# Second attention of a four-part model: row moves spread over three engines, another order of TensorE's work, and the row maxima sent by ScalarE

## The edit

The row moves of the first two head pairs, which SyncE issued apart from the high queries, are spread: SyncE keeps the keys' high parts, GpSimd issues all low parts, and ScalarE, which already issued the high queries, does so after its chunks 3 and 7 instead of 1 and 3. SyncE then issues pairs 2 to 7 and loads the output weights last; ScalarE splits those weights in step 20 instead of 4 (there are 80 steps with scores). The four DMAs with a task's maxima are issued by ScalarE right behind its eviction, not by SyncE. The first three units of scores wait only for the projection chunks that lay in their own banks. In each step TensorE issues the scores for the maxima before the value product.

```diff
@@ -1449,6 +1449,7 @@
         qk_mm, qk_hi_out, qk_lo_out = ak.sem("qk_mm"), ak.sem("qk_hi_out"), ak.sem("qk_lo_out")
         pair_in = [ak.sem(f"pair_in{i}") for i in range(HB // 2)]
         early_in = [ak.sem(f"early_in{i}") for i in range(2)]
+        first_lows_in = [[ak.sem(f"lows_in{half}{i}") for i in range(2)] for half in range(2)]
         v_mm, v_out = ak.sem("v_mm"), ak.sem("v_out")
         max_mm, max_out = ak.sem("max_mm"), ak.sem("max_out")
         least, high, parts_set = ak.sem("least"), ak.sem("high"), ak.sem("parts_set")
@@ -1475,24 +1476,13 @@
                 for r in range(2):
                     sp.dma_start(f32(kst[64 * r + KM:64 * r + KS, :, :]),
                                  two_ones[:, :].unsqueeze(1).broadcast_to([2, HB // 2, N])).then_inc(ones_in, 16)
-                sp.dma_start(wp_raw[:, :, :], w_proj).then_inc(wp_in, 16)
-                sp.dma_start(out_bias[:, :], b_proj.broadcast_to([P, E])).then_inc(wp_in, 16)
-
-                def first_group(half, landed):
+                def first_keys(half, landed):
                     cols = slice(half * C, (half + 1) * C)
-                    sp.wait_ge(qk_lo_out, 2 * half + 1)
-                    for p in range(2):
-                        for r in range(2):
-                            row_move(sp, p, r, qst, 1, q_lo[0], cols, landed[p])
                     sp.wait_ge(qk_hi_out, 2 * half + 2)
                     for p in range(2):
                         for r in range(2):
                             for k in range(2):
                                 row_move(sp, p, r, kst, k, f32(k_hi[0]), cols, landed[p])
-                    sp.wait_ge(qk_lo_out, 2 * half + 2)
-                    for p in range(2):
-                        for r in range(2):
-                            row_move(sp, p, r, kst, 2, k_lo[0], cols, landed[p])
 
                 def pair(p):
                     c = p // 4
@@ -1503,26 +1493,12 @@
                         for k, piece in enumerate((f32(k_hi[c]), f32(k_hi[c]), k_lo[c])):
                             row_move(sp, p, r, kst, k, piece, slice(0, N), pair_in[p])
 
-                def fold_in(k):
-                    g, c = TASKS[k]
-                    sp.wait_ge(parts_out, k + 1)
-                    for i in range(GH):
-                        r = i % 2
-                        sp.dma_start(f32(qst[64 * r + KM:64 * r + KS, 2 * g + i // 2, c * C:(c + 1) * C]),
-                                     rows_m[k % 2][2 * i:2 * i + 2, :]).then_inc(folded[k], 16)
-
-                first_group(0, early_in)
-                first_group(1, pair_in)
-                pair(2)
-                fold_in(0)
-                pair(3)
-                pair(4)
-                pair(5)
-                fold_in(1)
-                pair(6)
-                pair(7)
-                for k in range(2, 8):
-                    fold_in(k)
+                first_keys(0, early_in)
+                first_keys(1, pair_in)
+                for p in range(2, HB // 2):
+                    pair(p)
+                sp.dma_start(wp_raw[:, :, :], w_proj).then_inc(wp_in, 16)
+                sp.dma_start(out_bias[:, :], b_proj.broadcast_to([P, E])).then_inc(wp_in, 16)
 
             @block.gpsimd
             def _(pool):
@@ -1550,6 +1526,19 @@
                                             pattern=[[0, where.shape[1]], [1, P]], channel_multiplier=-1)\
                         .then_inc(st_cut, 1)
 
+                def first_lows(half, landed):
+                    cols = slice(half * C, (half + 1) * C)
+                    pool.wait_ge(qk_lo_out, 2 * half + 1)
+                    for p in range(2):
+                        for r in range(2):
+                            row_move(pool, p, r, qst, 1, q_lo[0], cols, landed[p])
+                    pool.wait_ge(qk_lo_out, 2 * half + 2)
+                    for p in range(2):
+                        for r in range(2):
+                            row_move(pool, p, r, kst, 2, k_lo[0], cols, landed[p])
+
+                for half in range(2):
+                    first_lows(half, first_lows_in[half])
                 split_max(0)
                 for s in range(NU):
                     if masked_key(s):
@@ -1579,16 +1568,21 @@
                     act.wait_ge(qk_mm, n + 1)
                     nc.scalar.activation(hi[:, half * C:(half + 1) * C], slot[n // 2 % 3][:, n % 2, :], ACT.Identity,
                                          bias=w.bias[:, col:col + 1]).then_inc(qk_hi_out, 1)
-                    if n == 1:
+                    if n == 3:
                         first_queries(0, early_in)
-                    if n == 3:
-                        first_queries(1, pair_in)
+                first_queries(1, pair_in)
 
                 def fold_out(k):
                     act.wait_ge(parts_mm, k + 1)
                     if k >= 2:
                         act.wait_ge(folded[k - 2], 16 * GH)
                     nc.scalar.activation(rows_m[k % 2][:, :], mix_ps[0:2 * GH, :], ACT.Copy).then_inc(parts_out, 1)
+                    g, c = TASKS[k]
+                    act.wait_ge(parts_out, k + 1)
+                    for i in range(GH):
+                        r = i % 2
+                        act.dma_start(f32(qst[64 * r + KM:64 * r + KS, 2 * g + i // 2, c * C:(c + 1) * C]),
+                                      rows_m[k % 2][2 * i:2 * i + 2, :]).then_inc(folded[k], 16)
 
                 def exp_of(s):
                     k, kb, pairs, w = KEYS[s]
@@ -1609,7 +1603,7 @@
                 for s in range(STEPS):
                     if s < NU:
                         exp_of(s)
-                    if s == 4:
+                    if s == NU // 4:
                         act.wait_ge(wp_in, 32)
                         nc.scalar.activation(wp_hi[:, :, :], wp_raw[:, :, :], ACT.Copy).then_inc(wp_hi_set, 1)
                     if s in fold_step:
@@ -1700,7 +1694,7 @@
 
                     was = before[unit]
                     if was is None:
-                        pe.wait_ge(qk_lo_out, 8)
+                        pe.wait_ge(qk_lo_out, 4 + 2 * turn.index(unit))
                     elif was[0] == "max":
                         pe.wait_ge(max_out, was[1] + 1)
                     else:
@@ -1711,7 +1705,11 @@
                     width = c1 - c0
                     if k < 5 and i == END[k] - len(max_units(TASKS[k][1])):
                         for pair in range(2):
-                            pe.wait_ge(early_in[pair] if k == 0 else pair_in[2 * TASKS[k][0] + pair], 16 * 12)
+                            if k < 2:
+                                pe.wait_ge((early_in, pair_in)[k][pair], 16 * 8)
+                                pe.wait_ge(first_lows_in[k][pair], 16 * 4)
+                            else:
+                                pe.wait_ge(pair_in[2 * TASKS[k][0] + pair], 16 * 12)
                     slot_free(("max", i))
                     for j, pair in enumerate(pairs):
                         p = 2 * TASKS[k][0] + pair
@@ -1803,11 +1801,10 @@
                 for s in range(STEPS):
                     if s < NU:
                         scores_t(s)
+                        for i in beside(s):
+                            max_scores(i)
                     if s in pv_step:
                         times_v(*pv_step[s])
-                    if s < NU:
-                        for i in beside(s):
-                            max_scores(i)
                     if s in fold_step:
                         fold(fold_step[s], outs)
                         folds += 1
```

## The computation

```python
def _L0_attn_b_ref(x, w_attn, b_attn, w_proj, b_proj):
    B, T, E = x.shape            # 1, 1024, 256
    H = N_HEAD                   # 16
    hd = E // H                  # 16
    qkv = x @ w_attn + b_attn
    q, k, v = jnp.split(qkv, 3, axis=-1)
    ...                          # each to (B, H, T, hd)
    q = _apply_rope(q, cos, sin)     # angle depends on the head index
    k = _apply_rope(k, cos, sin)
    scores = jnp.einsum('bhtd,bhsd->bhts', q, k)
    causal = jnp.tril(jnp.ones((T, T), dtype=bool))
    scores = jnp.where(causal[None, None], scores, jnp.float32(-jnp.inf))
    attn = jax.nn.softmax(scores, axis=-1) * E ** (-0.5)
    o = jnp.einsum('bhts,bhsd->bhtd', attn, v)
    o = o.transpose(0, 2, 1, 3).reshape(B, T, E)
    return o @ w_proj + b_proj

x = x + attn_a(layernorm(x))
x = x + ffn(layernorm(x))
x = x + _L0_attn_b_ref(_layernorm(x, axis=-1), ...)
x = x + ffn(layernorm(x))
```

## The kernel as it stood

| What | Value |
|---|---|
| median of 3 runs | 1219.17 us (1216.72 to 1220.47) |
| profiled execution, its own time | 1209.56 us |
| its span | 1207.8 us |
| TensorE busy over the span | 1074.0 us (89%) |
| VectorE, ScalarE, GpSimd busy | 846.2, 627.4, 359.1 us |
| TensorE busy and granted clock, 885 to 890 us | 1.40 of 5 us, 0.99 |
| 890 to 895 us | 1.53 of 5 us, 0.50 |
| 895 to 900 us | 5.00 of 5 us, 0.50 |
| 900 to 910 us | 9.05 of 10 us, 0.82 |
| 930 to 940 us | 3.41 of 10 us, 0.50 |
| 1000 to 1010 us | 8.98 of 10 us, 1.00 |

### Profiler output for the unedited kernel

The page is one execution under the profiler, slowest core; times in us unless marked ns, Lnnn a source line. Parts: engine busy times, 40 slices in busy tenths (PEclk is TensorE's granted clock), DMA queues, the critical chain, the costliest instruction groups (busy, mean ns, idle before and its releaser), DMA issues. The chain is left out here.

```text
span 1207.8 us, 22897 instructions
## 1 busy us (share of the span) xinstructions
PE 1074.0 (89%) x7488; PEld 887.0 (73%) x7488; DVE 846.2 (70%) x1878; ACT 627.4 (52%) x1152; POOL 359.1 (30%) x361
## 2 busy tenths in 40 slices
PE   4899999999999999999999957899376889767995
PEld 4799999999999999999999957555363333366553
DVE  5578777877877787787787764676647575365675
ACT  3566656655655665666566523365112567622661
POOL 4333313312432331342233222633101122325231
PEclk9899999999999999999999986899776899968998
DMA  7900000000000000000000018232235300064234
GB/s 211 188 19 14 4 11 14 13 0 13 13 0 13 13 13 0 13 13 0 0 0 1 1 58 286 85 96 75 77 83 95 54 2 2 2 266 109 76 92 131
DMA packets 38740, 65.18 MB, mean 54 GB/s; under 512 B 6358, under 2 KB 29750, under 8 KB 37526
## 3 DMA queue, kind: packets, MB, share of 16 engines
q1 hardware_dynamic: 34326, 53.36, 16.6%
q0 software_dynamic: 3840, 10.51, 2.5%
q10 hardware_dynamic: 512, 0.53, 0.2%
HBM read 39.95 MB, written 17.87 MB: 48 GB/s over the span
## 5 line engine op out<-in xcount | busy, mean ns | idle before, releaser
L448 ACT ACTIVATE a_pt_hi<-a_t_ps 128x512 fp32r<-128x512 f32 x256 | 139.3, 596 | 108.0 <-PE a_t_ps L649 107.6
L525 DVE TENSOR_REDUCE a_neg_max<-a_s_ps 128x1 f32<-128x1024 f32 x128 | 156.1, 1219 | 37.4 <-PE a_s_ps L175 37.1
L533 DVE TENSOR_TENSOR a_pt_lo<-a_t_ps,a_pt_hi 128x512 fp32r<-128x512 f32 x256 | 164.1, 682 | 8.0 <-ACT a_pt_hi L448 1.0
L173 PE MATMUL a_pv_ps<-a_pt_hi,a_v_hi 128*128 128x256 f32 x512 | 154.6, 302 | 1.0 <-DVE a_ot_lo L539 1.0
L502 DVE CUSTOM_DVE_ANT_0 a_junk<-a_qkv 128x128 f32<-128x128 f32 x256 | 99.0, 387 | 78.7 <-ACT a_qkv L412 72.5
L339 POOL TENSOR_TENSOR a_rrms<-a_msq,a_minus_half 128x8 f32<-128x8 f32 x32 | 52.5, 1640 | 333.4 <-DVE a_msq L509 333.4
L436 ACT ACTIVATE a_probs<-a_s_ps,a_neg_max 128x1024 f32<-128x1024 f32 x128 | 143.6, 1122 | 4.1 <-DVE a_neg_max L525 4.1
L175 PE MATMUL a_pv_ps<-a_pt_hi,a_v_lo 128*128 128x256 f32 x512 | 144.3, 282 | 0.0
L174 PE MATMUL a_pv_ps<-a_pt_lo,a_v_hi 128*128 128x256 f32 x512 | 144.1, 281 | 0.0
L412 ACT ACTIVATE a_qkv<-a_mm_ps 128x384 f32<-128x384 f32 x124 | 61.0, 492 | 154.8 <-PE a_mm_ps L175 154.8
L649 PE MATMUL a_t_ps<-m_ident,a_probs 128*128 128x128 f32 x1024 | 133.0, 272 | 0.1
(11 more groups left out here) (257 smaller groups left out, 2393.6 us busy)
## 6 DMA issues: line engine op xcount, KB each, us to landing
moe_w_sb<-in_w SPq DMA_DIRECT2D x8, 1408.0 KB, 11.6
sorted_rows_moe<-a_blank SPq DMA_DIRECT2D x8, 771.0 KB
moe_xg<-sorted_rows_moe SPq DMA_DIRECT2D x48, 128.5 KB, 2.1
a_w_raw<-in_w_qkv SPq DMA_DIRECT2D x16, 384.0 KB, 3.0
moe_w_sb<-in_w2a SPq DMA_DIRECT2D x2, 2048.0 KB, 23.6
moe_rows<-results SPq DMA_DIRECT2D x16, 256.0 KB, 4.9
a_wo_raw<-in_w_o SPq DMA_DIRECT2D x1, 2048.0 KB
moe_w_sb<-in_w2b SPq DMA_DIRECT2D x2, 768.0 KB, 24.1
```

The source lines that it names most:

```text
L173: nc.tensor.matmul(out, w_hi, x_hi, start=start, stop=False, **kw)
L448: nc.scalar.activation(pt_hi[J % 2][:, 4 * a:4 * a + 4, (t % 2) * P:(t % 2 + 1) * P], t_ps[a][:, :, :], ACT.Copy).then_inc(p_hi_out, 1)
L525: nc.vector.tensor_reduce(neg_max[:, q:q + 1], s_ps[q][:, :], AX.X, ALU.max, negate=True).then_inc(s_max, 1)
L533: nc.vector.tensor_tensor(pt_lo[t // 2 % 2][where], t_ps[a][:, :, :], f32(pt_hi[t // 2 % 2][where]), ALU.subtract).then_inc(p_lo_out, 1)
```

## A guess before measuring

Two gaps of TensorE were taken to bound the stage where the change acts. The terms 4 + 2 + 5 + 2 - 5 gave 8 us gained, from 1219.2 to about 1211 us, with a range of 1202 to 1219.

## On the chip

The kernel now needs 0.97% more time.

| | before | after |
|---|---|---|
| median, us (8 runs each) | 1216.68 | 1227.53 |
| lowest to highest, us | 1214.44 to 1220.47 | 1225.39 to 1239.50 |
| ratio to before, with its 95% interval | 1 | 1.0097 (1.0073 to 1.0122) |
| profiled execution: span, us | 1207.8 | 1224.9 |

The kernel became 11 us slower by the medians. The two profiled executions lie 17.1 us apart, since that of before is one of its shorter ones. What follows is read from these two, so its sums are to be held against 17 us and not against 11.

A forecast was written before the change was run, and what follows sets the result against it.

The forecast's parts named there:

- about 0.8 us should reach TensorE each time: Six later tasks: ScalarE held 2.5 us by four issues, partly hidden by three bank pairs; 5 us lost in all.
- The strongest way to the other side: ScalarE's holds reach TensorE whole, 15 us, and GpSimd's issues undo the start's gain: 1227 us; slower by over 0.3%: 0.10.
- The start: Stage start: last evictions some 3 us sooner, first maxima about 4 us sooner, 2 us more from shorter waits behind them.
- The second task: Second task's maxima: issue starts near 929 instead of 934.83, taking about 5 us off TensorE's gap before the keyed scores.
- The order: Maxima ahead of value products: VectorE gets one product's time more; 2 us gained of 7.4 us keyed scores wait.

## Afterwards

### Why the prediction was wrong

- **The main cause: ScalarE's issues.** A task's maxima leave in four DMAs, and their issue holds ScalarE for 2.4 us. The next exponential waits behind them, and TensorE waits 3.1 to 3.6 us for the bank at four of the six later tasks. Then its granted clock falls to 0.50, for some 8 us behind the first of these waits and for 20 us behind the last. With SyncE sending the maxima of the six later tasks, and nothing else altered, the kernel took 1202.37 us, 0.986 of before, where the full change took 1227.53 us. The Trainium skill, page "TensorE: Matmul & The Clock Gate", section "Architectural detail: the array is 16× 32×32, not 1× 128×128", calls ScalarE's queue a strict first-in first-out; the trace agrees, as the exponential started 2.51 us late behind issues that it did not need.
- **The step that failed: "about 0.8 us should reach TensorE each time".** It took the three pairs of banks for a cushion against most of 2.5 us. They are none here: the third unit of scores behind those that the delayed exponential has to read needs their very bank, and they are TensorE's next work in its order. Five of the six tasks became 4.2 to 5.9 us longer, one 0.5 us; the term was 26.5 us by the two traces and not 5, and taking these issues off ScalarE gave back 25 us by the medians. It also counted the six later tasks only. The second task's early send held ScalarE too, and TensorE waited 2.94 us at 929.62; no run takes this hold out alone.
- **What was left out: the clock.** The prediction spoke of the clock only as a gain at the start, and never asked what a hold would do to it. Twelve matmuls whose result nothing reads, put into each of four holds, kept it at 1.00, and the kernel took 1219.44 us, 0.9987 of before, against 1.0097 for the full change. In their traces a long task went from 27.69 to 24.80 us, and to 22.18 without the holds. So about half of a hold's price is the hold and half the slow clock behind it. The Trainium skill, same page, section "Part 1: The HAM clock gate", says that "activity releases the throttle"; here the clock was indeed kept by work that nothing needed. The Trainium skill, same page, section "HAM oscillation — how this bites in real kernels", describes a fault of this kind, a DMA wait in each round of a loop that brings the clock down each time. The trace agrees as to the repeated fall, here behind a wait for ScalarE: the clock fell to 0.50 behind each of the four waits, where before had 1.00 throughout.
- **The strongest way to the other side had the right cause.** It named holds that reach TensorE whole, 15 us, together with a lost start, and gave 1227 us; the median was 1227.53. The number agrees by chance: the start's gain was kept, and the holds cost more than whole.
- **The start: the 4 us came, the 2 us behind them did not.** Forecast were first maxima 4 us sooner and 2 us more from shorter waits. The first scores came 4.0 us sooner (889.43 against 893.47), and the first task's maxima were evicted 3.7 us sooner (904.64 against 908.36). At the second task's eviction 2.5 us of that were left (925.83 against 928.29). No run parts the spread of the row moves from the first units' shorter waits. GpSimd's sixteen low moves took 0.48 us each, not the estimated 0.99, and ended at 885.31, not near 893.
- **The second task: right in kind, somewhat too large.** The early send was put at 5 us. From the eviction of its maxima to its keyed scores it took 5.9 instead of 10.2 us, a gain of 4.3 us. With the start these scores came 6.7 us sooner (931.77 against 938.48), where 11 us had been forecast. With order and late sends both undone, the kernel took 1209.18 us, 0.993 of before. So the gains of the start and of the early send are real and last to the end.
- **The order: too small, and by another path.** Maxima ahead of value products were put at 2 us, by less waiting for VectorE. In the traces that waiting did shrink, from 7.4 to 2.0 us for the keyed scores, but scores for maxima now wait for ScalarE's exponential, 5.4 us even with SyncE's sends. With SyncE sending the six later tasks' maxima, the new order measured 7 us less than the old by the medians (1202.37 against 1209.18), with intervals that just touch. With all sends on ScalarE the old order took 1243.66 us, 16 us more than the new. The traces place 3.7 us of the gain between the second and the third task's eviction, where TensorE's clock is back at 1.00 some 10 us sooner (in the window 930 to 940 us it reads 0.80 against 0.50); behind the later holds, too, it stayed low for longer with the old order. That the clock is the whole reason is not shown. That the order was the cause of the loss is refuted.

### What to carry to other kernels

An engine that feeds a tight rotation of buffers should not issue DMAs inside it, however early that makes them: ask whether the data is late at all. Here it was late for the second task only, by a SyncE queue full of other moves; for the later tasks SyncE was idle, and the send had steps to spare. Price a hold by the wait of the engine behind it plus the granted clock after that wait, and look for both where the clock is at 1.00 with little idle time.

### What the runs showed of the hardware

- The length of one wait did not tell whether TensorE's granted clock would fall. It fell to 0.50 behind waits of 1.41 us (twice) where one of 1.31 us left it at 1.00, in the same kernel. Behind a wait of 1.89 us it stayed at 1.00 in the kernel before (at 1037.82) and fell in the kernel with both the order and the late sends undone (at 1029.28; the window 1032 to 1034 us reads 0.50). In the kernel where SyncE sends the six later tasks' maxima it fell behind 1.15 and 0.93 us, 2.4 us apart.
- In the full change with value products first again it fell behind 2.21 us of idle time and the window 970 to 980 us, 13 us and more behind that gap, still read 0.74.
- A row move of 16 rows cost GpSimd 0.48 us of issue (sixteen from 877.54 to 885.31 us), and ScalarE 0.62 us in the block of eight that took 5.00 us. A send of two rows cost ScalarE and SyncE 0.57 to 0.62 us. The Trainium skill, page "Trainium Kernel Development and Optimization", section "Key Constraints", says that issuing from several engines only saves the sequencer's issue time; the trace agrees in so far as issue time was gained at the start: ScalarE's last four evictions began at 886.90 instead of 889.87 us, with one block of eight issues ahead of them and not two.
- The price of an issue varied: ScalarE's eight took 6.96 us in the kernel after, beside issues of SyncE and GpSimd, and its first eight in the kernel before took 7.25 us, beside SyncE's alone. Why these took longer than 5.00 us is not shown.
- Repeated runs of one kernel differed along with their mean granted clock. Ten runs of the kernel with the order and the late sends undone went from 1200.79 us at a mean of 0.941 to 1214.41 us at 0.926.
